# Routing, split maxima and residual moved off VectorE in an attention and mixture-of-experts block

### What does this kernel compute?

```python
scores = cov + var_comp                      # per head, 512 x 512
attn = softmax(scores, axis=-1)
x = x + ga * ((attn @ v) @ Wo)
h = layernorm(x) * (1 + cb) + sb
top_vals, top_ids = top_k(h @ router_w.T + router_b, 2)
top_probs = softmax(top_vals)
for e in range(8):                           # tokens of expert e, in order
    tok, slot = nonzero(top_ids == e, size=CAPACITY)
    out[tok] += (a * silu(b)) @ W_out[e] * probs[tok, slot]
x = x + gb * out
```

### What does the change do?

The split of the maxima moves to GpSimd for units 4 to 15. For batches 0 to 2, GpSimd also takes over the gap of the two largest logits, the one-hot choices, the mask, the weights (the reciprocal as a power of -1), the slots and the running count; VectorE copies the ranks out of PSUM. For those batches the residual is added by TensorE, as a product of the identity and `x` into the bank of the output product, and ScalarE copies the sum to `x_sb`; ScalarE also scales all four tiles of the second norm instead of two. The output product goes from step 4 to 5 (in the keys' banks instead of the queries'), its statistics from 5 to 6, the scaling from 7 to 8, the transpose of `h2` from 9 to 11, the router from 10 to 12, the largest logits from 11 to 13, the exponential of the gap from 12 to 14 and the ranks from 13 to 14. The last batch keeps its functions, behind attention. The diff, cut:

```diff
+        def xn2_written(eng, n):
+
+            eng.wait_ge(xn2_act, n + 1)
+            if n >= B - 1:
+                eng.wait_ge(xn2_ok, n - B + 2)
+
+        def split_max(eng, ops, u):
+
+            whole = neg_max[:, u % 2, :].rearrange("p (w c) -> p w c", w=SIDES)
+            high, low = max_pair[:, u % 2, :, 0, :], max_pair[:, u % 2, :, 1, :]
+            eng.wait_ge(max_ok, (u + 1) * QT)
+            if u >= 2:
+                eng.wait_ge(max_t, u - 1)
+            ops.tensor_copy(high, whole).then_inc(mhi_ok, 1)
+            eng.wait_ge(mhi_ok, u + 1)
+            ops.tensor_tensor(low, whole, high, ALU.subtract).then_inc(mlo_ok, 1)
...
+            def choose(b):
+
+                wide = [P, 2, TB, NE]
+                pool.wait_ge(topi_ok, b + 1)
+                if b > 0:
+                    pool.wait_ge(gexp_ok, b)
+                nc.gpsimd.tensor_tensor(gap[:, :], top[:, :, 1], top[:, :, 0], ALU.subtract).then_inc(gap_ok, 1)
+                link(nc.gpsimd.tensor_copy(choice_f[:, :, :], top_i[:, :, 0:2].rearrange("p t k -> p k t")))
+                nc.gpsimd.tensor_copy(routed[:, b % 2, :, FIRST], choice_f[:, 0, :])
+                link(nc.gpsimd.tensor_tensor(chosen[:, :, :, :], expert_of[:, None, None, :].broadcast_to(wide),
+                                             choice_f[:, :, :, None].broadcast_to(wide), ALU.subtract))
+                nc.gpsimd.tensor_scalar(chosen[:, :, :, :], chosen[:, :, :, :], 0.0, None, ALU.is_equal).then_inc(chosen_ok, 1)
+                pool.wait_ge(chosen_ok, b + 1)
+                if b > 0:
+                    pool.wait_ge(place_mm, b)
+                nc.gpsimd.tensor_tensor(mask[:, :, :], chosen[:, 0], chosen[:, 1], ALU.add).then_inc(mask_ok, 1)
+
+            def weigh(b):
+
+                pool.wait_ge(gexp_ok, b + 1)
+                nc.gpsimd.tensor_scalar_add(gap_den[:, :], gap_exp[:, :], 1.0).then_inc(den_ok, 1)
+                pool.wait_ge(den_ok, b + 1)
+                nc.gpsimd.tensor_tensor(routed[:, b % 2, :, W1], gap_den[:, :], minus_one[:, :], ALU.pow).then_inc(w1_ok, 1)
+                pool.wait_ge(w1_ok, b + 1)
+                nc.gpsimd.tensor_tensor(routed[:, b % 2, :, W2], routed[:, b % 2, :, W1], gap_exp[:, :], ALU.mult
+                                        ).then_inc(w2_ok, 1)
+
+            def slots_of(b):
+
+                pool.wait_ge(pos_used, b + 1)
+                nc.gpsimd.tensor_scalar(over[:, :, :], rank_f[:, :, :], float(CAP), float(NOWHERE), ALU.is_gt, ALU.mult)
+                link(nc.gpsimd.tensor_tensor(place[:, :, :], rank_f[:, :, :], slot0[:, None, :].broadcast_to([P, TB, NE]), ALU.add))
+                nc.gpsimd.tensor_tensor(place_ok[:, :, :], place[:, :, :], over[:, :, :], ALU.add).then_inc(placed_ok, 1)
+                pool.wait_ge(placed_ok, b + 1)
+                nc.gpsimd.tensor_tensor(pick[:, :, :, :], chosen[:, :, :, :], place_ok[:, None, :, :].broadcast_to([P, 2, TB, NE]),
+                                        ALU.mult).then_inc(pick_ok, 1)
+                pool.wait_ge(pick_ok, b + 1)
+                link(nc.gpsimd.tensor_tensor(pick4[:, :, :, :], pick[:, :, :, 0:4], pick[:, :, :, 4:8], ALU.add))
+                link(nc.gpsimd.tensor_tensor(pick2[:, :, :, :], pick4[:, :, :, 0:2], pick4[:, :, :, 2:4], ALU.add))
+                nc.gpsimd.tensor_tensor(dest_f[:, :, :], pick2[:, :, :, 0], pick2[:, :, :, 1], ALU.add).then_inc(dest_sum, 1)
+                pool.wait_ge(dest_sum, b + 1)
+                nc.gpsimd.tensor_copy(dest[:, b % 2, :].rearrange("p (k t) -> p k t", k=2), dest_f[:, :, :]).then_inc(dest_ok, 1)
+
+            def count_up():
+
+                link(nc.gpsimd.tensor_tensor(count2[:, :, :], mask[:, 0:2, :], mask[:, 2:4, :], ALU.add))
+                link(nc.gpsimd.tensor_tensor(count[:, :], count2[:, 0, :], count2[:, 1, :], ALU.add))
+                link(nc.gpsimd.tensor_tensor(carry[:, :], carry[:, :], count[:, :], ALU.add))
+                nc.gpsimd.tensor_copy(carry_b[:, :], carry[:, :]).then_inc(carryb_ok, 1)
+
+            def scatter(job, choices=(0, 1)):
...
             for g in range(G - 1):
                 next_values(0, g)
+            split_max(pool, nc.gpsimd, G)
+            next_values(0, G - 1)
             for b in range(1, B):
-                job = JOBS[b - 1]
-                next_values(b - 1, G - 1)
+                u, job = b * G, JOBS[b - 1]
                 if b == 1:
-                    split(3)
+                    split_max(pool, nc.gpsimd, u + 1)
+                    split_qk(3)
                 tokens(b - 1)
+                split_max(pool, nc.gpsimd, u + 2)
                 if b + 1 < B:
                     next_values(b, 0)
                 roots(job)
+                if b == 1:
+                    split_var(3)
+                rows(job)
+                split_max(pool, nc.gpsimd, u + 3)
                 if b + 1 < B:
                     next_values(b, 1)
-                rows(job)
+                choose(b - 1)
                 if b + 1 < B:
+                    split_max(pool, nc.gpsimd, u + 4)
                     next_values(b, 2)
-                scatter(job)
+                weigh(b - 1)
+                slots_of(b - 1)
+                count_up()
+                scatter(job, (0,))
+                if b + 1 < B:
+                    split_max(pool, nc.gpsimd, u + 5)
+                    next_values(b, G - 1)
+                scatter(job, (1,))
...
+            def post_residual(job):
+                b, n, t0, t1, _ = job
+                act.wait_ge(wo_mm, n + 1)
+                nc.scalar.activation(x_sb[:, b * TB + t0:b * TB + t1, :].rearrange("p t e -> p (t e)"), columns(job, "wo", P),
+                                     ACT.Copy).then_inc(x1_ok, 1)
+
             def scale_2(job):
 
                 b, n, t0, t1, _ = job
...
-                for t in range((t0 + t1) // 2, t1):
+                for t in range(t0 if b < B - 1 else (t0 + t1) // 2, t1):
...
                             elif r == 1 and now == 3 and b > 0:
                                 post_attnT(JOBS[b - 1])
-                            elif r == 1 and now == 9 and b > 0:
+                            elif r == 1 and now == 5 and b > 0:
+                                post_residual(JOBS[b - 1])
+                            elif r == 1 and now == 11 and b > 0:
                                 post_h2T(JOBS[b - 1])
-                        if b > 0 and now == 7:
+                        if b > 0 and now == 8:
                             scale_2(JOBS[b - 1])
-                        if b > 0 and now == 12:
+                        if b > 0 and now == 14:
                             post_gap(JOBS[b - 1])
...
+            def ranks(b):
+
+                dve.wait_ge(place_mm, b + 1)
+                if b > 0:
+                    dve.wait_ge(placed_ok, b)
+                nc.vector.tensor_copy(rank_f[:, :, :], columns(JOBS[b], "place", NE).rearrange("p (t n) -> p t n", n=NE)
+                                      ).then_inc(pos_used, 1)
 
             def turn(b, now):
 
                 if now == 1 and b > 0 or now == 9:
                     denominators(2 * b - (now == 1))
                     normalise(2 * b - (now == 1))
-                elif now == 4 and b > 0:
-                    residual(JOBS[b - 1])
-                elif now == 10 and b > 0:
+                elif now == 12 and b > 0:
                     logits(JOBS[b - 1])
-                elif now == 13 and b > 0:
-                    places(JOBS[b - 1])
+                elif now == 14 and b > 0:
+                    ranks(b - 1)
 
             def beside(b, now, r):
 
                 done = JOBS[b - 1]
-                if (now, r) == (5, 0):
+                if (now, r) == (6, 0):
                     stats_2(done, 0)
-                elif (now, r) == (5, 1):
+                elif (now, r) == (6, 1):
                     stats_2(done, 1)
-                elif (now, r) == (5, 2):
+                elif (now, r) == (6, 2):
                     moments_2(done)
-                elif (now, r) == (5, 3):
+                elif (now, r) == (6, 3):
                     vareps_2(done)
-                elif (now, r) == (7, 1):
-                    scale_2(done)
-                elif (now, r) == (11, 0):
+                elif (now, r) == (13, 0):
                     largest(done)
-                elif (now, r) == (11, 1):
+                elif (now, r) == (13, 1):
                     experts(done)
...
             for n in range(LEAD):
                 row_max(n)
                 if n == QT - 1:
                     mod_columns(1)
-                    split_max(0)
+                    split_max(dve, nc.vector, 0)
             for b in range(B):
                 for now in range(G * TB):
                     s = b * G * TB + now
@@ -1222,8 +1292,8 @@
                         n = s * HU + r + LEAD
                         if n < QUERIES:
                             row_max(n)
```

(94 more changed lines are left out.)

### Where does the old version spend its time?

The page is one execution under the profiler, slowest core; times in us unless marked ns, Lnnn a source line. Parts: engine busy times, 40 slices in busy tenths (PEclk is TensorE's granted clock), DMA queues, the critical chain, the costliest instruction groups (busy, mean ns, idle before and its releaser), DMA issues.

```text
span 311.3 us, 5182 instructions
## 1 busy us (share of the span) xinstructions
PE 255.0 (82%) x1622; PEld 111.3 (36%) x1622; DVE 237.6 (76%) x632; ACT 177.7 (57%) x355; POOL 134.3 (43%) x157
## 2 busy tenths in 40 slices
PE   6768796988897998999998999998989697999000
PEld 6333241121221232322332322232317597899000
DVE  4977798999999999999999999999323530345045
ACT  2453344788787779678779687778892220322000
POOL 7224756998005723005513004604027763167434
PEclk9598799899999999999999999999999989999755
DMA  7254200168611351012454263400000003211193
GB/s 206 66 177 147 83 0 1 36 197 319 214 53 58 100 189 59 1 58 83 142 179 122 71 192 88 152 0 1 4 3 21 4 15 81 61 51 42 42 295 105
DMA packets 30026, 28.93 MB, mean 93 GB/s; under 512 B 4975, under 2 KB 24878, under 8 KB 29744
## 3 DMA queue, kind: packets, MB, share of 16 engines
q1 hardware_dynamic: 27792, 26.16, 26.5%
q0 software_dynamic: 1536, 2.05, 2.0%
q10 hardware_dynamic: 672, 0.40, 0.4%
HBM read 15.12 MB, written 14.52 MB: 95 GB/s over the span
## 4 chain that ended last, share of the span: by engine, by line
DVE 43%; PE 27%; issue 9%; POOL 8%; DMA 6%; ACT 5%; SPq 1%; POOLq 0%; ACTq 0%; DVEq 0%
DVE neg_max L976 29%; PE ps L1444 7%; PE ps L1432 6%; POOL choice_rows L697 4%; POOL slot_rows L660 3%; ACT probs L822 3%; PE ps L1421 3%; DVE xn L911 2%; DVE max_pair L988 2%; PE ps L1342 2%; PE ps L1363 2%; DMA qk<-choice_rows 2%; PE ps L1326 1%; PE ps L1629 1%; PE ps L1493 1%
## 5 line engine op out<-in xcount | busy, mean ns | idle before, releaser
L976 DVE TENSOR_REDUCE neg_max<-ps 128x1 f32<-128x512 f32 x256 | 158.8, 679 | 3.6 <-PE ps L1421 3.1
L822 ACT ACTIVATE probs<-ps 128x512 f32<-128x512 f32 x256 | 136.9, 602 | 37.7 <-PE ps L1432 37.2
L1432 PE MATMUL ps<-q_op,k_op 56*128 56x512 bf16 x256 | 78.3, 385 | 11.2 <-ACT probs L822 7.2
L1421 PE MATMUL ps<-k_op,q_op 54*128 54x512 bf16 x256 | 82.7, 390 | 3.3 <-DVE neg_max L976 2.7
L1444 PE MATMUL ps<-probs,v_op 128*32 128x512 f32 x512 | 69.0, 611 | 2.1 <-ACT probs L822 2.1
L660 POOL DMA_INDIRECT slot_rows<-routed,dest x32 | 31.7, 991 | 43.0 <-DVE dest L1147 34.5
L1432 PEld LDWEIGHTS ps<-q_op,k_op 56*128 56x128 bf16 x256 | 18.8, 94 | 87.1 <-ACT probs L822 74.3
L1421 PEld LDWEIGHTS ps<-k_op,q_op 54*128 54x128 bf16 x256 | 19.7, 93 | 28.6 <-DVE neg_max L976 25.0
L1373 PE MATMUL ps<-ident 128*128 128x128 f32 x191 | 26.3, 300 | 3.1 <-POOL ident L534 1.6
L557 POOL COPY v_op<-v_raw 128x128 f32<-128x128 f32 x16 | 4.5, 291 | 53.6 <-PE ps L1444 47.9
L1373 PEld LDWEIGHTS ps<-ident 128*128 128x128 f32 x191 | 24.5, 156 | 4.1 <-issue 2.5
(11 more groups left out here) (171 smaller groups left out, 312.1 us busy)
## 6 DMA issues: line engine op xcount, KB each, us to landing
q_op<-q_stack SPq DMA_DIRECT2D x32, 108.0 KB
k_op<-k_stack SPq DMA_DIRECT2D x32, 108.0 KB
choice_rows<-sq SPq DMA_DIRECT2D x2, 1024.0 KB, 7.4
qk<-choice_rows SPq DMA_DIRECT2D x8, 256.0 KB, 4.4
q_stack<-qk_part SPq DMA_DIRECT2D x4, 384.0 KB, 2.5
k_stack<-qk_part SPq DMA_DIRECT2D x4, 384.0 KB, 2.5
slot_rows<-xn SPq DMA_DIRECT2D x2, 528.0 KB, 3.7
probs<-slot_rows SPq DMA_DIRECT2D x4, 264.0 KB, 3.6
```

Source lines behind the costliest of these rows:

```text
L822: nc.scalar.activation(probs[:, t % 2, h, :], ps[:, back_bank("key", n), :], ACT.Exp).then_inc(exp_ok, 1)
L976: nc.vector.tensor_reduce(out=neg_max[:, n // QT % 2, col:col + 1], in_=ps[:, front_bank("query", n), :], axis=AX.X, op=ALU.max, negate=Tr ...
L1421: mm(ps[:, front_bank("query", n), :], q_op[rows, u % G, h % HS, t * P:(t + 1) * P], k_op[rows, u % G, h % HS, :], start=True, stop=True). ...
L1432: mm(ps[:, back_bank("key", n), :], k_op[rows, g, h % HS, t * P:(t + 1) * P], q_op[rows, g, h % HS, :], start=True, stop=True).then_inc(ke ...
```

### How long did it take before?

| | |
|---|---|
| median of 3 runs | 313.09 us (313.04 to 315.11) |
| profiled execution, its own time | 313.36 us |
| its span | 311.3 us |
| TensorE busy | 255.0 us (82%) |
| VectorE busy | 237.6 us (76%) |
| ScalarE busy | 177.7 us (57%) |
| GpSimd busy | 134.3 us (43%) |
| chain that ended last | DVE 43%, PE 27%, issue 9%, POOL 8%, DMA 6%, ACT 5% |

### Faster or slower?

Run time went up by 7.6%.

The changed kernel took 337.58 us (median of 4 runs, 334.59 to 338.82), against 314.1 us before in the same comparison: 1.0764 times as long, 95% interval 1.0708 to 1.082. The profiled execution took 334.59 us, with a span of 332.8 us against 311.3. I had forecast 308.6 us.

What follows compares the result with a forecast made beforehand. It took VectorE to bound attention, with TensorE close behind: -7.5 us there and +4 us at the end give -3.5, taken as -4.5 in case TensorE follows better; so 308.6 us, range 303.5 to 314.

Steps and rivals of the forecast that it cites:

- VectorE sets the pace in attention; TensorE and ScalarE are close.: Attention, about 50 to 210 us: VectorE is busy 39.66 of the last 40 us, TensorE 38.10, ScalarE 31.02.
- The change takes about 12 us of work off that stage, and 7 to 8 us of time.: Attention: VectorE loses about 12 us of work; TensorE and ScalarE follow only partly, so 7 to 8 us come off.
- The split on GpSimd arrives in time.: Attention, at TensorE's transposes of the maxima: no late split on GpSimd, so no cost for it in the sum.
- the strongest way to slower: Attention: late splits on GpSimd stop TensorE about 1 us at each of twelve transposes; 317 us; slower overall 0.13.
- The scatter of batch 2 starts later and costs 4 us.: Behind attention: batch 2's places come a step later (2.4 us), slots and counts take 3.5, not 1.5; 4 us lost.
- Later work is unchanged.: Behind batch 2's scatter, to the end of the kernel: no change in time, nothing added to the sum.

### Why was the prediction wrong?

**The main cause.** GpSimd works off its instructions in program order, and the change put a split of 0.4 us, which TensorE needs at a fixed step of every unit, behind long or waiting work of the routing: two row products of 1.27 us, the choices (which wait for the logits), four scatters of about 1.3 us each. TensorE, which keeps its own order too, stopped at the transpose of the maxima in seven of twelve units, 14.7 us in all. With each split put ahead of that work on GpSimd, and the same operations on the same engines, the kernel took 318.8 instead of 337.6 us and attention ended at 234.65 instead of 249.86 us; with the splits back on VectorE it took 319.8 us. That is shown. The change's second loss, 6.3 us, is a later scatter of batch 2 behind attention (fourth step below). The Trainium skill, "TensorE: Matmul & The Clock Gate", in the table at its head, has GpSimd's queue as strictly first in, first out. The trace agrees, with 10.64 us of idle in front of an instruction that waited for the logits while the next split, which needed none of them, came only behind it.

**Step by step.**

- *VectorE sets the pace in attention; TensorE and ScalarE are close.* Right. With each row maximum of the kernel before taken over half of its columns, attention ended 7.45 us earlier, and no more.
- *The change takes about 12 us of work off that stage, and 7 to 8 us of time.* Wrong in size. VectorE's load did fall by 12.6 us, but 7.45 us is all that came off when the halved maxima brought it from 114.2 to 80.8 us busy in the 115 us from 90 to 205 us, without any added work. With its splits in time and the same halved maxima, the changed kernel ended attention 4.9 us later than that: I put this down to the changed work and steps of TensorE and ScalarE, which no run took apart. With the splits in time, the stage ended 1.16 us earlier than before (234.65 against 235.81 us), not 7.5, and with the splits on VectorE and the rest moved 0.29 us later. I had divided what VectorE loses by a factor for overlap. I should have asked how soon the next two engines take over, from rows that showed TensorE with 1.9 us free in 40.
- *The split on GpSimd arrives in time.* This was the step that failed. I had it as the strongest way to slower, with about 1 us at each of twelve transposes and 317 us in all, and kept it out of the sum. The mechanism was right and the price too low: seven stops of 2.1 us on average, up to 4.0, and a granted clock of 0.64 in the 4 us behind the stop of 2.65 us that I looked at. The order of the diff, with durations from the trace before (row products 1.28 us, issues of scatters 1.27 us apart), pointed to it without any run: two row products and a split are 3 us of GpSimd between the scaled rows, made at step 8, and the transpose at step 10, and four issues are 5 us. In the changed kernel the row products of batch 0 began 2.0 us before TensorE reached that transpose.
- *The scatter of batch 2 starts later and costs 4 us.* The mechanism held, the size didn't: 6.3 us. The ranks came 2.1 us closer to the end of attention, and from the ranks to the first scatter it took 6.5 us instead of about 2.3. Those 6.5 us are 0.55 us until the weights could begin, as ScalarE's exponential had moved from step 12 to 14 too, 1.7 us of weights with their power of 1.04 us, 2.5 us of slots, 1.0 us of counts, and 0.7 us of issue. Slots and counts took the 3.5 us that I had; the wait and the weights, 2.3 us, were the terms left out. In all eight profiled kernels, before, after and changed in one thing, the span ends 79.7 to 80.8 us behind the start of this scatter. With the splits first and that routing one or two steps earlier, the scatter started 1.93 us ahead of the end of attention instead of 2.13 us behind it; five of ten executions took 3.2 us less than with the splits first alone, and the other five 321 to 322 us, which is more, so the gain is shown for a part of the executions only.
- *Later work is unchanged.* Nearly: the span behind the start of the scatter is 1.1 us longer. The granted clock was 0.50 from 260 to 272 us, behind the wait of 7.7 us for the last batch's rows, where before the change it was down for some 4 us (0.57 from 248 to 252 us). That this makes the 1.1 us was not tried.

Together: the span grew by 21.5 us, of which 14.05 us lie in attention, 6.3 us in the later scatter and 1.1 us behind it. The medians differ by 23.5 us.

On the clock: in the 4 us behind the stop of 2.65 us the granted clock was 0.64, TensorE having been busy 1.47 of the 4 us before, and the values' products took 1.51 instead of 1.07 us. It was 0.57 from 140 to 144 us, behind a stop of 2.21 us, and 0.50 from 208 to 212 us, behind the stop of 3.98 us; behind the other stop of 2.21 us, at 192 us, and those of 1.36 us and less it stayed at 1.00. From 208 to 212 us TensorE was busy all the time, and in the next 4 us it had 0.99. The Trainium skill, "TensorE: Matmul & The Clock Gate", Part 1, says that the throttled clock is the default and activity releases it, between 1.2 and 2.4 GHz; the trace agrees. With the splits first the clock was 1.00 from 85 us to the end of attention. How much of the 15.2 us between the two ends of attention is clock, and how much the stops alone, wasn't separated.

### What carries over to other kernels?

An operation that another engine needs at a fixed step must not stand behind work that waits for something later, however short it is and however idle its new engine looks. Before moving it, lay out the new engine's order with durations and the step at which each piece becomes ready and is wanted; the share of busy time (43% on GpSimd here) says nothing of that. And relieve an engine only after asking what the next one allows: here an engine that was busy 114.2 of 115 us gave back just 7.5 us when its load in such a stretch fell to 80.8 us.

### What did the runs show of the hardware?

- Small operations cost about the same on either engine: a split's first half of 128 x 16 took 0.20 us on GpSimd and 0.18 us on VectorE. The power is the exception, with 1.04 us for 128 x 4 where VectorE's reciprocal took 0.17 us.
- The same small operation on VectorE can be held up by GpSimd. Before the change, six of the nine subtractions of the split between 90 and 205 us took 0.17 to 0.18 us; the other three took 2.04, 1.21 and 1.20 us, and each had begun 0.10 to 0.12 us behind the start of a GpSimd operation on two tensors of 512 or 1024 elements a partition and ended 0.03 to 0.04 us behind its end. So 4.5 of the 5.5 us that VectorE's rows give for it were in these three, and a split that met no such operation cost VectorE 0.35 us.
- TensorE's granted clock fell behind stops of 2.21, 2.65 and 3.98 us, to 0.50 to 0.64 in 4 us, in a stage in which it had been at 1.00; behind another stop of 2.21 us it did not.
- With VectorE busy 59 or 70% of the time, TensorE and ScalarE were busy 89 to 90% and 82%.
